# Masked attention's last batch: keys of the second pass before the last five value tiles, and two engines for its turned tiles

### Which function is being tuned?

```python
q = _split_heads(query @ wq_k + wq_b, H)
k = _split_heads(key_in @ wk_k + wk_b, H)      # key_in = value = ctx_1024 [8, 1601, 512]
v = _split_heads(value @ wv_k + wv_b, H)
logits = jnp.einsum('bhqd,bhkd->bhqk', q, k) / jnp.sqrt(jnp.asarray(dh, q.dtype))
neg = (1.0 - mask.astype(q.dtype)) * -1000000000.0
logits = logits + neg[:, None, :, :]
attn = jax.nn.softmax(logits, axis=-1)
attn = attn * group_prob[:, None, :, :]
out = jnp.einsum('bhqk,bhkd->bhqd', attn, v)
out = out.transpose(0, 2, 1, 3).reshape(query.shape[0], -1, H * dh)
return out @ wo_k + wo_b
```

### What was edited?

In the batches before the last the order stays. In the last batch TensorE runs value tiles 0 to 7, the second pass's eight keys, then scores of the second pass in turn with turned tiles and multiplies of the first pass, then value tiles 8 to 12, the first pass's last two multiplies, and the second pass's turned tiles and multiplies. The ring's order, ScalarE's and VectorE's programs follow this. VectorE copies every second turned tile (u = 1, 3) in the second pass of the last batch too, and the counts of the two copy semaphores are changed to fit. The multiplies of the second pass stand one group of turned tiles behind.

```diff
@@ -1249,7 +1250,7 @@
             return [("t", b, gg, i // HG, i % HG) for i in range(first, end)]
 
         order = [("k", 0, 0, c, a) for c in range(4) for a in range(2)]
-        for b in range(B):
+        for b in range(B - 1):
             for j in range(NJ):
                 order += [("v", b, j)]
                 if b and j < 5:
@@ -1258,13 +1259,22 @@
                 order += [("k", b, 1, i // 2, i % 2)]
                 if i < 7:
                     order += turn_items(b, 0, 2 * i, 2 * i + 2 if i < 6 else 16)
-            if b < B - 1:
-                for i in range(8):
-                    order += [("k", b + 1, 0, i // 2, i % 2)]
-                    if i >= 6:
-                        order += turn_items(b, 1, 2 * i - 12, 2 * i - 10)
-            else:
-                order += turn_items(b, 1, 0, 16)
+            for i in range(8):
+                order += [("k", b + 1, 0, i // 2, i % 2)]
+                if i >= 6:
+                    order += turn_items(b, 1, 2 * i - 12, 2 * i - 10)
+        LAST = B - 1
+        for j in range(8):
+            order += [("v", LAST, j)]
+            if j < 5:
+                order += turn_items(LAST - 1, 1, 2 * j + 4, 2 * j + 6 if j < 4 else 16)
+        for i in range(8):
+            order += [("k", LAST, 1, i // 2, i % 2)]
+            if i >= 6:
+                order += turn_items(LAST, 0, 2 * i - 12, 2 * i - 10)
+        order += turn_items(LAST, 0, 4, 16)
+        order += [("v", LAST, j) for j in range(8, NJ)]
+        order += turn_items(LAST, 1, 0, 16)
         bank_of = {item: n % RING for n, item in enumerate(order)}
         before = {item: order[n - RING] if n >= RING else None for n, item in enumerate(order)}
 
@@ -1291,14 +1301,14 @@
             return 2 * b + gg + 1
 
 
-        def by_dve(gg, u):
-            return gg == 0 and u % 2 == 1
+        def by_dve(b, gg, u):
+            return (gg == 0 or b == LAST) and u % 2 == 1
 
         def n_t_act(b, gg, jg, u):
-            return 24 * b + (8 + 4 * jg + u + 1 if gg else 2 * jg + u // 2 + 1)
+            return 24 * b + (8 + 4 * jg + u + 1 if gg and b < LAST else 8 * gg + 2 * jg + u // 2 + 1)
 
         def n_t_dve(b, gg, jg, u):
-            return 8 * b + 2 * jg + u // 2 + 1
+            return 8 * b + 8 * gg + 2 * jg + u // 2 + 1
 
         def chunk(c):
             return slice(CH0[c], CH0[c] + CHW[c])
@@ -1368,7 +1378,7 @@
                     jg, u = i // HG, i % HG
                     j0, j1 = JG[jg]
                     n = n_multiply(b, gg, jg)
-                    if by_dve(gg, u):
+                    if by_dve(b, gg, u):
                         continue
                     if u == 0 and n > SLOTS:
                         act.wait_ge(multiplied, n - SLOTS)
@@ -1386,32 +1396,40 @@
             for i in range(8):
                 key(0, 0, i)
             for b in range(B):
-                last = b == B - 1
                 if b:
                     for j in range(5):
                         shares(b - 1, 1, 2 * j + 4, 2 * j + 6 if j < 4 else 16)
                     outputs(b - 1, 1)
+                if b == LAST:
+                    break
                 for h in range(HG):
                     exp(b, 0, h)
                 for i in range(8):
                     key(b, 1, i)
                     if i < 7:
                         shares(b, 0, 2 * i, 2 * i + 2 if i < 6 else 16)
-                    if i % 2 and not last:
+                    if i % 2:
                         split_T(b + 1, i - 1, i)
                 outputs(b, 0)
-                if last:
-                    for h in range(HG):
-                        exp(b, 1, h)
-                    shares(b, 1, 0, 16)
-                    outputs(b, 1)
-                else:
-                    for i in range(8):
-                        key(b + 1, 0, i)
-                        if 1 <= i < 5:
-                            exp(b, 1, i - 1)
-                        if i >= 6:
-                            shares(b, 1, 2 * i - 12, 2 * i - 10)
+                for i in range(8):
+                    key(b + 1, 0, i)
+                    if 1 <= i < 5:
+                        exp(b, 1, i - 1)
+                    if i >= 6:
+                        shares(b, 1, 2 * i - 12, 2 * i - 10)
+            for h in range(HG):
+                exp(LAST, 0, h)
+                key(LAST, 1, h)
+            for i in range(4, 8):
+                key(LAST, 1, i)
+                if i >= 6:
+                    shares(LAST, 0, 2 * i - 12, 2 * i - 10)
+            shares(LAST, 0, 4, 16)
+            for h in range(HG):
+                exp(LAST, 1, h)
+            outputs(LAST, 0)
+            shares(LAST, 1, 0, 16)
+            outputs(LAST, 1)
 
         @block.vector
         def _(dve):
@@ -1456,22 +1474,21 @@
                 dve.scalar_tensor_tensor(out=pr[:, h, :], in0=pr[:, h, :], scalar=rinv[:, h:h + 1],
                                          in1=gn[:, :], op0=ALU.mult, op1=ALU.mult).then_inc(share_ready, 1)
 
-            def shares(b, first, end):
+            def shares(b, first, end, gg=0):
                 for i in range(first, end):
                     jg, u = i // HG, i % HG
                     j0, j1 = JG[jg]
-                    n = n_multiply(b, 0, jg)
-                    if not by_dve(0, u):
+                    n = n_multiply(b, gg, jg)
+                    if not by_dve(b, gg, u):
                         continue
                     if u == 1 and n > SLOTS:
                         dve.wait_ge(multiplied, n - SLOTS)
-                    dve.wait_ge(turned, n_turn(b, 0, jg, u))
+                    dve.wait_ge(turned, n_turn(b, gg, jg, u))
                     dve.tensor_copy(pT[0:JR[j0], n % SLOTS, u, 0:j1 - j0, :],
-                                    ps_r[0:JR[j0], bank_of["t", b, 0, jg, u], 0:(j1 - j0) * P].rearrange("p (j q) -> p j q", q=P)).then_inc(t_dve, 1)
+                                    ps_r[0:JR[j0], bank_of["t", b, gg, jg, u], 0:(j1 - j0) * P].rearrange("p (j q) -> p j q", q=P)).then_inc(t_dve, 1)
 
             split_T(0, *range(8))
             for b in range(B):
-                last = b == B - 1
                 mask_scores(b, 0, 0, 0, 1)
                 values(b, 0)
                 mask_scores(b, 0, 0, 1, 4)
@@ -1488,35 +1505,43 @@
                 mask_scores(b, 0, 3)
                 maxima(b, 0)
                 values(b, 7)
+                if b == LAST:
+                    break
                 for h in range(HG):
                     share(b, 0, h)
                     values(b, 8 + h)
                 values(b, 12)
                 shares(b, 0, 4)
-                if not last:
-                    split_T(b + 1, 0, 1)
+                split_T(b + 1, 0, 1)
                 mask_scores(b, 1, 0, 0, 2)
                 shares(b, 4, 6)
                 mask_scores(b, 1, 0, 2, 4)
-                if not last:
-                    split_T(b + 1, 2)
+                split_T(b + 1, 2)
                 shares(b, 6, 8)
-                if not last:
-                    split_T(b + 1, 3)
+                split_T(b + 1, 3)
                 shares(b, 8, 10)
                 mask_scores(b, 1, 1, 0, 3)
                 shares(b, 10, 12)
                 mask_scores(b, 1, 1, 3, 4)
-                if not last:
-                    split_T(b + 1, 4, 5)
+                split_T(b + 1, 4, 5)
                 shares(b, 12, 16)
                 mask_scores(b, 1, 2)
-                if not last:
-                    split_T(b + 1, 6, 7)
+                split_T(b + 1, 6, 7)
                 mask_scores(b, 1, 3)
                 maxima(b, 1)
                 for h in range(HG):
                     share(b, 1, h)
+            for h in range(HG):
+                share(LAST, 0, h)
+            for c in range(4):
+                shares(LAST, 4 * c, 4 * c + 4)
+                mask_scores(LAST, 1, c)
+            maxima(LAST, 1)
+            for h in range(HG):
+                values(LAST, 8 + h)
+                share(LAST, 1, h)
+            values(LAST, 12)
+            shares(LAST, 0, 16, 1)
 
         @block.tensor
         def _(pe):
@@ -1529,7 +1554,7 @@
                         pe.wait_ge(k_ready, n_key(*held[1:]))
                     elif kind == "v":
                         pe.wait_ge(v_ready, n_value(*held[1:]))
-                    elif by_dve(held[2], held[4]):
+                    elif by_dve(b, held[2], held[4]):
                         pe.wait_ge(t_dve, n_t_dve(*held[1:]))
                     else:
                         pe.wait_ge(t_act, n_t_act(*held[1:]))
@@ -1581,8 +1606,8 @@
             def multiply(b, gg, jg):
                 j0, j1 = JG[jg]
                 n = n_multiply(b, gg, jg)
-                pe.wait_ge(t_act, n_t_act(b, gg, jg, 3 if gg else 2))
-                if gg == 0:
+                pe.wait_ge(t_act, n_t_act(b, gg, jg, 3 if gg and b < LAST else 2))
+                if gg == 0 or b == LAST:
                     pe.wait_ge(t_dve, n_t_dve(b, gg, jg, 3))
```

(65 more changed lines are left out.)

### What does the profiler show before the change?

One profiled execution on the slowest core, in us unless ns is written; L12 is line 12 of the kernel. 1 busy time (PEld: TensorE's weight loads), 2 busy tenths in 40 slices (PEclk: granted clock), 3 DMA queues, 4 the chain that ended last, 5 costly groups with the idle time before them and its releaser, 6 DMA issues. The chain is left out here.

```text
span 1880.5 us, 32055 instructions
## 1 busy us (share of the span) xinstructions
PE 1713.0 (91%) x13456; PEld 1339.0 (71%) x13456; DVE 924.2 (49%) x1601; ACT 626.7 (33%) x950; POOL 295.8 (16%) x125
## 2 busy tenths in 40 slices
PE   6997789999985999999999999999977999995877
PEld 3446668888765787878888787878765777773555
DVE  3225563343433554546464655545544845524655
ACT  2224343332323253334344343525243312221232
POOL 0004022231202000000000000000001523323741
PEclk9998989999997999999999999999987999996788
DMA  9943033132115021211212130303003222215400
GB/s 351 370 154 101 18 124 131 67 112 89 67 49 146 1 71 37 69 39 54 54 36 71 28 80 18 89 1 96 16 2 108 95 85 74 68 35 158 145 16 23
DMA packets 82710, 157.40 MB, mean 84 GB/s; under 512 B 10113, under 2 KB 45569, under 8 KB 76946
## 3 DMA queue, kind: packets, MB, share of 16 engines
q1 hardware_dynamic: 82578, 155.49, 26.1%
HBM read 154.43 MB, written 1.05 MB: 83 GB/s over the span
## 5 line engine op out<-in xcount | busy, mean ns | idle before, releaser
L1546 PE MATMUL cross_ps_r<-cross_T_hi,kv_wk_hi 128*128 128x400 f32 (+1 forms) x512 | 185.3, 362 | 14.7 <-ACT cross_keys L1357 7.8
L1440 DVE CUSTOM_DVE_ANT_0 cross_pr<-cross_ps_s,cross_mask 128x400 f32<-128x400 f32 (+2 forms) x256 | 134.8, 571 | 92.3 <-PE cross_ps_s L1566 91.9
L1546 PE MATMUL cross_ps_r<-cross_T_lo,kv_wk_hi 128*128 128x400 f32 (+1 forms) x512 | 178.3, 348 | 0.0
L1546 PE MATMUL cross_ps_r<-cross_T_hi,kv_wk_lo 128*128 128x400 f32 (+1 forms) x512 | 178.0, 348 | 0.0
L1555 PE MATMUL cross_ps_r<-kv_wv_hi,cross_T_hi 128*128 128x512 f32 (+1 forms) x416 | 170.0, 409 | 0.0
L1555 PE MATMUL cross_ps_r<-kv_wv_hi,cross_T_lo 128*128 128x512 f32 (+1 forms) x416 | 163.9, 394 | 0.0
L1555 PE MATMUL cross_ps_r<-kv_wv_lo,cross_T_hi 128*128 128x512 f32 (+1 forms) x416 | 163.9, 394 | 0.0
L1357 ACT ACTIVATE cross_keys<-cross_ps_r,cross_bk 128x400 f32<-128x400 f32 (+1 forms) x128 | 76.0, 595 | 246.3 <-PE cross_ps_r L1546 246.3
L1376 ACT ACTIVATE cross_pT<-cross_ps_r 128x512 f32<-128x512 f32 (+1 forms) x192 | 92.3, 514 | 159.3 <-PE cross_ps_r L1578 158.6
L1430 DVE TENSOR_TENSOR cross_vals<-cross_ps_r,cross_bv 128x512 f32<-128x512 f32 (+1 forms) x104 | 71.6, 689 | 144.0 <-PE cross_ps_r L1555 141.4
L1578 PE MATMUL cross_ps_r<-all_ident,cross_pr 128*128 128x128 f32 (+1 forms) x832 | 120.2, 283 | 14.6 <-DVE cross_pr L1456 9.2
(11 more groups left out here) (257 smaller groups left out, 3321.7 us busy)
## 6 DMA issues: line engine op xcount, KB each, us to landing
moe_raw<-in_w SPq DMA_DIRECT2D x27, 1024.0 KB, 5.0
ctx_raw_T<-in_ctxT SPq DMA_DIRECT2D x24, 1024.0 KB, 14.2
kv_raw_T<-in_ctxT SPq DMA_DIRECT2D x48, 400.0 KB
ctx_rows_first<-in_ctxN SPq DMA_DIRECT2D x8, 1024.0 KB, 9.8
att_raw_v<-in_a_wv SPq DMA_DIRECT2D x8, 1024.0 KB, 6.3
att_raw_o<-in_a_wo SPq DMA_DIRECT2D x16, 512.0 KB, 4.3
kv_raw_T<-in_ctxT SPq DMA_DIRECT2D x16, 402.0 KB
cross_mask<-in_mask SPq DMA_DIRECT2D x16, 400.2 KB, 4.8
```

The lines of the kernel that those rows point to most:

```text
L1440: dve.tensor_tensor_reduce(pr[:, h, cols], ps_s[:, h, 0:CHV[c]], neg[:, cols], 1.0, LOW, ALU.add, ALU.max, cmax[:, h, c:c + 1]).then_inc(m ...
L1546: mm = pe.matmul(ps_r[:, at, 0:CHW[c]], w, t, start=(k == 0 and n == 0), stop=(k == KT - 1 and n == 2))
```

### How fast was the old version?

| | us |
|---|---|
| median of 3 runs | 1886.22 (1885.13 to 1886.64) |
| profiled execution | 1882.27 |
| its span | 1880.5 |
| TensorE (PE) busy | 1713.0 (91%) |
| VectorE (DVE) busy | 924.2 (49%) |
| ScalarE (ACT) busy | 626.7 (33%) |

### What was predicted before the run?

TensorE was taken to bound the last batch: 26.7 us against 38.3 us before, 11.6 us less, with about 1.5 us given back, gave 1876.1 us, range 1873.5 to 1880.5 us.

### Did it help?

The edit saved 0.7% of the run time.

The changed kernel takes 1872.05 us (median of 4 runs, 1869.06 to 1873.46), the kernel before 1886.25 us (1885.13 to 1886.64) beside it: 14.2 us less, ratio 0.993 with an interval of 0.9917 to 0.9942. The profiled execution takes 1869.06 us with a span of 1867.3 us.

A forecast was written before the change was run, and what follows sets the result against it.

The forecast's parts named there:

- The main cause: Last batch, second pass's softmax: the last five value tiles, 14.0 us, run beside it, where TensorE waited 6.5 us.
- Wait and clock: Second pass's softmax, last batch: TensorE waits 6.5 us for the first share, then runs first turned tiles at clock 0.50.
- The first softmax under the keys: Last batch, first pass: its softmax gets the eight longer key tiles instead of value tiles, so nothing should open there.
- The second copying engine: Second pass's turned tiles, last batch: it saves little, since at full clock the turning itself sets the pace.
- the two sides of the sum: Last scores to output's copy, last batch: 26.7 us after, against 24.3 + 14.0 = 38.3 us before, 11.6 us less.
- The give-back: Last batch: about 1.5 us lost to TensorE waiting for VectorE's masking and value tile 12's add behind the fourth share.
- The tail: After last scores: 14.0 us values, 1.7 us two multiplies, 5.8 us last half, 5.2 us turned tiles and multiply; 26.7 us.
- The way to the other side: Dense chain idles TensorE; clock 0.50 there (some 11 us) and in the 11 us tail; about 1887 us; slower: chance 0.02.

### Why the prediction had the cause right and the size too small

The prediction put the kernel at 1876.1 us, 10.1 us less than before, with a range of 1873.5 to 1880.5 us; it took 1872.05 us, 14.2 us less. Most figures below are of the stretch from the maxima of the last batch's first pass to the copy of its output.

**The main cause.** In the last batch of the masked attention TensorE had nothing to do while VectorE and ScalarE made the second pass's softmax: it waited 9.2 us for the shares, 6.5 us of it at once, and its granted clock fell to 0.50, the 1.2 GHz level. The change puts five value tiles, 14 us of work that had to be done anyway, into that gap. From the first pass's maxima to the output's copy the batch takes 57.7 us and not 70.5 us. With those five tiles put back to their old place, VectorE's adds and ScalarE's exponentials following them, and the rest of the change kept, the same stretch took 68.0 us: 10.3 of the 12.8 us are theirs.

**Wait and clock.** The prediction counted both in one sum. A kernel with the old order, whose wait was filled with useless matmuls, kept the clock at 1.00; its stretch was 2.9 us shorter (whole time 1882.63 against 1885.25 us), 2.6 us of it in the turned tiles and the multiply that had run at 0.50. So about 2.6 us of the 12.8 are the clock's, as it fell in the profile of the kernel before, and the other 10.2 us, by difference, are idle time filled with work. The Trainium skill ("TensorE: Matmul & The Clock Gate", Part 1) says that the throttled state is the default and that activity releases it; the traces here agree: 0.50 behind the 6.5 us wait, 1.00 with filler or values in it.

**The first softmax under the keys.** The eight key tiles, which take the value tiles' old place beside the first pass's softmax, were forecast to be longer and to open nothing. That held: seven of them took 15.3 us, the first pass's last share ended at 1359.6 us and its first turned tile began at 1363.8 us. Between 1348 and 1380 us TensorE waited for no share, and the trace names 0.2 us of waits for a copy.

**The second copying engine.** Forecast to save little, since turning sets the pace at full clock. That held: with the new order and ScalarE as the only copier the stretch took 58.1 us, 0.3 us more than with both (58.08 against 57.74 us), and that difference stands in the last multiply; eight turned tiles took 4.02 us against 4.00 us. With the second copying engine added to the old order alone the kernel took 1885.29 us against 1885.25 us.

**The step that failed: the two sides of the sum did not hold the same work.** The prediction set 26.7 us, from the last scores to the output's copy in the changed kernel, against 24.3 us for the same way plus 14.0 us of value tiles, 38.3 us, before. The 26.7 us contained 1.7 us for the first pass's last two multiplies, which before the change ran ahead of the last scores and were not counted in the 38.3 us. They belonged on both sides; the kernel before ran the pair in 1.33 us:

```profile
1391.82 1.33 PE L1597 MATMUL cross_ps_o<-cross_pT,cross_vals 128*32 128x64 f32 x80
```

That made the forecast gain too small by 1.3 us; the pair's size was near, since it now runs in 1.44 us.

**The give-back was set too high.** 1.5 us were allowed for TensorE waiting for VectorE's masking where scores and turned tiles stand without keys between them, and for value tile 12's add behind the fourth share. The way from the maxima to the end of the last scores shrank from 1394.0 - 1347.8 = 46.2 us to 1379.7 - 1348.1 = 31.6 us, 14.6 us. The moved work is 14.0 + 1.3 = 15.3 us, so 0.7 us was given back. The masking cost more than that: the last scores took 2.19 us instead of 0.93 us, and the weight loads between them waited twice for the masking of the chunk before. Against it a 0.5 us wait of TensorE for a key copy, at 1388.2 us in the kernel before, is gone. Value tile 12's add cost nothing: it ended at 1394.6 us, while TensorE was still in the multiplies that began at 1393.73 us.

**The tail was near.** From the last scores to the output's copy it is 1405.8 - 1379.7 = 26.1 us, 0.6 us less than the 26.7 us forecast. Together: 1.3 + 0.8 + 0.6 = 2.7 us, the distance between the 10.1 us forecast and the 12.8 us of the stretch.

**The range.** A stretch shorter by 12.8 us alone gives 1886.25 - 12.8 = 1873.45 us, at the edge of the range, whose lower end was 1873.5 us. The median of the four runs is 1872.05 us. Part of the difference can be scatter: the new order with ScalarE as the only copier ran at 1873.16 us against 1885.25 us, 12.1 us less. Against the 25 further runs of the kernel before, at 1885.25 us, the gain is 13.2 us. The 1.4 us between 12.8 and 14.2 us are no larger than the scatter of whole runs and are not shown to be the change's. Most of the miss in the stretch is the two terms above, 1.3 and 0.8 us.

**The way to the other side.** The prediction's rival was that the dense chain of scores, masking, turning and copying opens idle time and halves the clock, which would give 1887 us. It did not come: TensorE was busy 9.80 of 10 us in 1370:1380 and its clock 1.00. Nor does its price add up as written: 11 us there and 11 us of the tail at half speed would add up to 22 us to 1876.1 us, and 1887 us needs only half of that.

### What carries over to other kernels?

When the last round of a pipelined loop has no next round to hide under, keep some independent work of that round back for the last wait, and choose it at least as long as the wait: here 14 us of value tiles over a softmax for whose shares TensorE had waited 9.2 us in all. In the sum, write down the order of work before and after and tick off every piece on both sides, so that moved work cancels. A second engine for copies brings nothing where TensorE makes the tiles no faster than one engine copies them.

### What did the runs show of the hardware?

- The clock rose with turned tiles alone. With the two copying engines in the old order TensorE ran only transposes by the identity matrix (128x128, float32) from 1405.9 to 1415.7 us; the granted clock was 0.50 up to about 1415 us and 1.00 in 1415.0 to 1415.6 us, still among them. The Trainium skill ("TensorE: Matmul & The Clock Gate", Part 4: PE-mode transpose) states that the full rate does not engage for transpose-mode; here the measurement decides, for transposes that the profile lists as matmuls.
- The moment at which the clock came back differed while TensorE's work was the same: behind the same 6.5 us wait and the same turned tiles it rose 5.7 us after the tiles that follow the last share began in one profile and 3.1 us in another, worth 1.2 us on 20 matmuls and the multiply behind them.
- The code ahead of the change is the same, yet the first pass's maxima of the last batch came between 1346.73 and 1353.09 us in six profiles, and the last multiply took 1.39 to 2.03 us up to the output's copy. A whole time on one run therefore says little about a gain of 1 us; a stretch between two marks in the trace says more, once it is looked up in which piece the difference lies.
